# Quantised weight rounded inside the attention's pair loop, row sums on VectorE, query/key/value weights loaded by pair, and a second feed-forward product by tokens

## The diff under test

In p0 the weight is no longer rounded: VectorE takes the rows' sums of X, ScalarE the squares, and only the weight's first two chunks and the query/key/value weights of two pairs are loaded. The rounding goes on in pa in 24 parts (three for each chunk), one behind every second query/key group and behind every group of values, from the first pair on: the maximum and the scale; the two rounding steps; the eight transposes on TensorE and the copy. Each chunk is stored by itself, and the next loads of the weight and of the pairs' weights are issued as work goes on. In pc5 the second product now has the hidden features as the stationary operand (128 tokens at a time) and w2 as the moving one, accumulates eight token tiles in all eight PSUM banks over four slices of w2, and VectorE adds each 128x512 result straight into X with the row sum in the same instruction; the copy to SBUF and the transposes are gone. ScalarE takes the squares of a half's rows behind that half. In the second layer the addition of the spilled residual is done at the start of the stage.

```diff
-    iK, iKT, iV, iVT, iAT = [sb("inv%d" % i, [128, 512], F32, stA) for i in range(5)]
+    INVB = sb("INVB", [128, 2560], F32, stA)
+    iK, iKT, iV, iVT, iAT = [INVB[:, i * 512:(i + 1) * 512] for i in range(5)]
...
-    FWS = tuple(sem["fw%d" % i] for i in range(4))
-    pst = ExitStack()
-    WQB = AE3
-    psW = [ps("psW%d" % i, [128, 1024], BF16, pst) for i in range(2)]
+    FWS = (sem["fw0"], sem["fw1"])
+    WQS = (sem["wqs0"], sem["wqs1"])
+
+    def wrow(c):
+
+        return INVB[:, (c % 2) * 1024:(c % 2 + 1) * 1024]
+
+    def load_fw(sp, c):
+        sp.dma_start(out=wrow(c), in_=fw[c * 128:(c + 1) * 128, :]).then_inc(FWS[c % 2].h, 16)
+
     with nc.Block("p0") as block:
         @block.sync
         def _(sp):
             for q in range(4):
                 sp.dma_start(out=X[:, q * 4096:(q + 1) * 4096].rearrange("p (t d) -> p t d", t=4),
                              in_=by_tile(x_in)[:, q * 4:(q + 1) * 4]).then_inc(XIN[q].h, 16)
-            for dst, src in ((IDB, c_idb), (IDF, c_idf), (CG, c_g), (CEYE, c_eye[:, 0:512]),
+            for dst, src in ((IDB, c_idb), (CG, c_g), (IDF, c_idf), (CEYE, c_eye[:, 0:512]),
                              (ONEF, c_onef), (ONEB, c_oneb)):
                 sp.dma_start(out=dst[:, :], in_=src).then_inc(sem["consts"].h, 16)
-            for q in range(4):
-                sp.dma_start(out=XNFM[:, q * 4096:(q + 1) * 4096].bitcast(F32).rearrange("p (c n) -> p c n", c=2),
-                             in_=by_chunk(fw)[:, 2 * q:2 * q + 2]).then_inc(FWS[q].h, 16)
-            sp.wait_ge(*sem["wqe"].at(NCH))
-            sp.dma_start(out=by_chunk(wqs), in_=QK[:, :].rearrange("p (c n) -> p c n", c=NCH)).then_inc(sem["wqs"].h, 16)
-            sp.dma_start(out=wss.rearrange("o (c p) -> p (o c)", p=128), in_=ROWS[:, 8:16],
-                         allow_slow_non_contiguous=True).then_inc(sem["wqs"].h, 16)
+            load_fw(sp, 0)
+            load_fw(sp, 1)
 
         @block.gpsimd
         def _(g):
             g.wait_ge(*XIN[3].dma(1))
-            for p in range(4):
-                load_qkv(g, p)
+            load_qkv(g, 0)
+            load_qkv(g, 1)
 
         @block.scalar
         def _(s):
             s.wait_ge(*sem["czcol"].at(1))
-            ln_act(s, lambda tt: XIN[tt // 4].dma(1))
+            ln_squares(s, XTMPF[:, 0:1024], lambda tt: XIN[tt // 4].dma(1))
+            ln_sqrt(s)
 
         @block.vector
         def _(v):
             v.memset(CZCOL[:, 0:1], 0.0)
             v.memset(CZCOL[:, 1:2], EPS * 1024.0 * 1024.0).then_inc(sem["czcol"].h)
-            for c in range(NCH):
-                w = XNFM[:, c * 2048:(c + 1) * 2048].bitcast(F32)
-                if c % 2 == 0:
-                    v.wait_ge(*FWS[c // 2].dma(1))
-                v.reduce_max(out=ROWS[:, c:c + 1], in_=w, axis=AX.X, apply_absolute_value=True)
...
-            ln_dve(v, False)
-
-        @block.tensor
-        def _(t):
-            t.wait_ge(*sem["consts"].dma(6))
-            for c in range(NCH):
...
-    pst.close()
-    ln_close(False)
+            for tt in range(NTT):
...
+    psB = psI[:, :].bitcast(BF16)
+    WQB = iAT.bitcast(BF16)
+
+    def wout(c):
+        return SOFT2[:, (c % 2) * 512:(c % 2 + 1) * 512].bitcast(BF16)
+
     with nc.Block("pa") as block:
+        @block.sync
+        def _(sp):
+            for c in range(NCH):
+                if c + 2 < NCH:
+                    sp.wait_ge(*sem["wq"].at(c + 1))
+                    load_fw(sp, c + 2)
+                sp.wait_ge(*sem["wqe"].at(c + 1))
+                sp.dma_start(out=by_chunk(wqs)[:, :, c * 128:(c + 1) * 128],
+                             in_=wout(c).rearrange("p (j n) -> p j n", j=NCH)).then_inc(WQS[c % 2].h, 16)
+            sp.dma_start(out=wss.rearrange("o (c p) -> p (o c)", p=128), in_=ROWS[:, 8:16],
+                         allow_slow_non_contiguous=True).then_inc(sem["wss"].h, 16)
+
         @block.gpsimd
         def _(g):
+            load_qkv(g, 2)
+            g.wait_ge(*sem["ev"].at(8))
+            load_qkv(g, 3)
             for p in range(4, NCH):
+                g.wait_ge(*sem["qa"].at((1, 3, 5, 7)[p - 4]))
                 load_qkv(g, p)
             g.wait_ge(*sem["vp"].at(32))
...
+            def weight_turn():
+
+                n = wslots["n"]
+                wslots["n"] += 1
+                if n < 24 and n % 3 == 2:
+                    c = n // 3
+                    t.wait_ge(*sem["wq"].at(c + 1))
+                    if c:
+                        t.wait_ge(*sem["wqe"].at(c))
+                    for j in range(NCH):
+                        m = t.transpose(psB[:, j * 128:(j + 1) * 128], WQB[:, j * 128:(j + 1) * 128], IDB[:, :])
+                    m.then_inc(sem["wqt"].h)
...
                 st = max(k - 1, 0)
                 if st:
                     t.wait_ge(*sem["inv_dve"].at(st + 1))
+                else:
+                    t.wait_ge(*sem["wqe"].at(NCH))
...
                     qk(p, i)
+                    if i % 2:
+                        weight_turn()
...
                     values(p, g)
+                    weight_turn()
...
-            s.wait_ge(*sem["wqs"].dma(2))
...
+            def weight_part():
+
+                n = wslots["n"]
+                wslots["n"] += 1
+                if n >= 24:
+                    return
+                c, w = n // 3, wrow(n // 3)
+                if n % 3 == 0:
+                    v.wait_ge(*FWS[c % 2].dma(c // 2 + 1))
+                    v.reduce_max(out=ROWS[:, c:c + 1], in_=w, axis=AX.X, apply_absolute_value=True)
+                    v.drain()
+                    v.tensor_scalar(out=ROWS[:, 8 + c:9 + c], in0=ROWS[:, c:c + 1], scalar1=1e-8, scalar2=1.0 / 127.0,
+                                    op0=ALU.max, op1=ALU.mult)
+                    v.drain()
+                    v.reciprocal(out=ROWS[:, 16 + c:17 + c], in_=ROWS[:, 8 + c:9 + c])
+                elif n % 3 == 1:
+                    v.drain()
+                    v.tensor_scalar(out=w, in0=w, scalar1=ROWS[:, 16 + c:17 + c], scalar2=MAGIC, op0=ALU.mult, op1=ALU.add)
+                    if c:
+                        v.wait_ge(*sem["wqt"].at(c))
+                    v.drain()
+                    v.tensor_scalar(out=WQB, in0=w, scalar1=-MAGIC, scalar2=None, op0=ALU.add, op1=ALU.bypass
+                                    ).then_inc(sem["wq"].h)
+                else:
+                    v.wait_ge(*sem["wqt"].at(c + 1))
+                    if c >= 2:
+                        v.wait_ge(*WQS[c % 2].dma(c // 2))
+                    v.tensor_copy(out=wout(c), in_=psB).then_inc(sem["wqe"].h)
...
+                if k == 0:
+                    for w in (WQS[0].dma(4), WQS[1].dma(4), sem["wss"].dma(1)):
+                        v.wait_ge(*w)
...
-            v.wait_ge(*sem["wqs"].dma(2))
             for p in range(NCH):
                 for i in range(8):
                     if i % 2:
                         qk_out(p, i)
+                        weight_part()
...
                     values_out(p, g)
+                    weight_part()
...
             else:
-                og = n % 16 - 8
-                g.dma_start(out=dst.rearrange("p (c n) -> p c n", c=32),
-                            in_=by_chunk(bw2[l])[:, :, og * 128:(og + 1) * 128]).then_inc(wab[n % 2].h, 16)
+                og, k = (n % 16 - 8) // 4, n % 4
+                g.dma_start(out=dst.rearrange("p (c n) -> p c n", c=NCH),
+                            in_=by_chunk(bw2[l])[:, 8 * k:8 * k + 8, og * 512:(og + 1) * 512]).then_inc(wab[n % 2].h, 16)
...
-        psF = [ps("dpsF%d" % i + L, [128, 512], F32, st) for i in range(2)]
-        psH = [ps("dpsH%d" % i + L, [128, 512], F32, st) for i in range(4)]
+        psF = [ps("dpsF%d" % i + L, [128, 512], F32, st) for i in range(8)]
         rds = (sem["rda"], sem["rdb"])
 
         def hid(hc, lo, n):
@@ -1457,12 +1490,9 @@
             o = (hc % 16) * 1024 + lo
             return buf[:, o:o + n]
 
-        def add(v, k):
-            half, og, tg = k // 16, k // 2 % 8, k % 2
-            xs = X[:, :].rearrange("p (t d) -> p t d", t=NTT)[:, half * 8 + tg * 4:half * 8 + tg * 4 + 4,
-                                                             og * 128:(og + 1) * 128]
-            v.wait_ge(*sem["w2t"].at(k + 1))
-            v.tensor_tensor(out=xs, in0=xs, in1=four(psF[k % 2][:, :]), op=ALU.add).then_inc(sem["w2a"].h)
+        def acc(i):
+
+            return psF[(i + 4) % 8]
 
         with nc.Block("pc5" + L) as block:
             @block.gpsimd
@@ -1472,19 +1502,26 @@
                     if k < 8:
                         g.wait_ge(*sem["h"].at(64 * half + 8 * (k + 1)))
                     else:
-                        g.wait_ge(*sem["w2"].at(16 * half + 2 * (k - 7)))
+                        g.wait_ge(*sem["w2"].at(8 * (8 * half + k - 7)))
                     ff_load(g, n)
 
             @block.tensor
             def _(t):
-                def turn(k):
-                    t.wait_ge(*sem["w2c"].at(k + 1))
```

(145 more changed lines are left out.)

1 line of the change is left out of this document (removed).

## The computation

```python
x = x + attn_a(layernorm(x), w_qkv, w_proj)      # 16 heads, 64 landmarks, iterative inverse
x = x + ffn(layernorm(x), weight, bias)          # quantised
x = x + attn_b(layernorm(x), ...)                # 2 layers
x = x + ffn(layernorm(x), weight, bias)

def ffn(x, weight, bias):
    amax_w = clip(max(abs(weight), axis=-1), 1e-8); w_scale = amax_w / 127
    w_q = clip(round(weight / w_scale), -128, 127)
    x_q, x_scale = the same per token of x
    return matmul(x_q, w_q.T) * x_scale * w_scale.T + bias

# in each of the 2 layers of attn_b, after softmax attention:
    hid = layernorm(x) @ w1 + b1                 # 1024 -> 4096
    hid = hid * sigmoid(1.702 * hid)
    x = x + hid @ w2                             # 4096 -> 1024
```

## The kernel as it stood

| | |
|---|---|
| time before, median of 3 | 3050.66 us |
| the profiled execution, its own time | 3050.54 us |
| its span on the slowest core | 3049.0 us |
| TensorE matmul busy | 2683.5 us (88%) |
| VectorE busy | 849.4 us (28%) |
| ScalarE busy | 1708.3 us (56%) |
| mean granted TensorE clock, all cores | 0.958 to 0.962 |

### Its profile

How to read it: one execution, slowest core, us unless ns; L and a number is a source line. 1 busy time by engine, 2 the same in 40 slices (tenths; PEclk the granted TensorE clock), 3 DMA queues, 4 the chain that set the end, 5 groups by cost and what they waited for, 6 DMA issues and landing times. The chain is left out here.

```text
span 3049.0 us, 59797 instructions; the slowest of 8 cores (3025.2 to 3049.0 us)
## 1 busy us (share of the span) xinstructions
PE 2683.5 (88%) x24176; PEld 1422.5 (47%) x24176; DVE 849.4 (28%) x1767; ACT 1708.3 (56%) x1916; POOL 229.1 (8%) x175
## 2 busy tenths in 40 slices
PE   0799967659999997899999959999997899999947
PEld 0467633245555554544444435555554454444423
DVE  3333355852222220410100252222220320100248
ACT  4321225659999999542032048999999453023034
POOL 1100002200000000001000100000000001101113
PEclk9999978879999999999999979999999999999979
DMA  9900012232111101146756721211101045755842
GB/s 216 70 2 2 2 29 63 104 39 33 26 23 26 26 12 29 18 66 69 73 77 72 70 32 29 33 23 25 24 18 29 1 83 70 76 75 70 108 120 104
DMA packets 268460, 157.74 MB, mean 52 GB/s; under 512 B 212512, under 2 KB 249632, under 8 KB 268064
## 3 DMA queue, kind: packets, MB, share of 16 engines
q0 software_dynamic: 242864, 92.28, 28.7%
q1 hardware_dynamic: 25328, 61.63, 6.5%
HBM read 214.71 MB, written 18.88 MB: 77 GB/s over the span
## 5 line engine op out<-in xcount | busy, mean ns | idle before, releaser
L1358 ACT ACTIVATE XTMPF<-cpsS_l,cNEGC 128x1024 bf16<-128x1024 f32 x1024 | 1043.5, 1148 | 4.6 <-PE cpsS_l L1317 3.5
L1502 PE MATMUL dpsH_l<-XNFM,WBUF 128*128 128x512 bf16 x2048 | 442.7, 379 | 3.5 <-PEq L1075 3.5
L1301 PE MATMUL cpsV_l<-cVB_l,XTMPF 128*128 128x65 bf16 x8192 | 416.7, 195 | 1.7 <-ACT XTMPF L1358 1.7
L1301 PEld LDWEIGHTS cpsV_l<-cVB_l,XTMPF 128*128 128x128 bf16 x8192 | 300.8, 98 | 219.1 <-issue 219.1
L1252 PE MATMUL cpsp_l<-XNFM,WBUF 128*128 128x512 bf16 x1024 | 309.9, 383 | 16.7 <-DMA WBUF<-bwq 16.7
L1502 PEld LDWEIGHTS dpsH_l<-XNFM,WBUF 128*128 128x128 bf16 x2048 | 200.2, 98 | 244.6 <-issue 3.9
L1529 ACT ACTIVATE BIG<-dpsH_l,cB1C 128x512 bf16<-128x512 f32 x128 | 87.8, 687 | 367.4 <-PE dpsH_l L1502 367.4
L1562 DVE COPY SOFT<-dpsH_l 128x512 f32<-128x512 f32 x64 | 44.3, 692 | 824.6 <-PE dpsH_l L1515 819.3
L1515 PE MATMUL dpsH_l<-BIG,WBUF 128*128 128x512 bf16 x1024 | 231.4, 379 | 4.1 <-ACT cHID_l L1529 4.1
L1515 PE MATMUL dpsH_l<-cHID_l,WBUF 128*128 128x512 bf16 x1024 | 231.5, 379 | 0.0
L1316 PE MATMUL cpsS_l<-cQAB_l,cKAB_l 64*128 64x512 bf16 x512 | 196.9, 385 | 18.9 <-ACT XTMPF L1358 18.6
(11 more groups left out here) (265 smaller groups left out, 2959.7 us busy)
## 6 DMA issues: line engine op xcount, KB each, us to landing
WBUF<-bw POOLq DMA_DIRECT2D x64, 1024.0 KB, 11.4
X<-x SPq DMA_DIRECT2D x4, 2048.0 KB, 18.8
spill<-X SPq DMA_DIRECT2D x16, 512.0 KB, 2.6
cKBA_l<-cKAB_l SPq DMA_DIRECT2D x32, 256.0 KB, 3.7
XTMPF<-spill SPq DMA_DIRECT2D x16, 512.0 KB, 4.3
y<-X SPq DMA_DIRECT2D x16, 512.0 KB, 2.6
XNFM<-fw SPq DMA_DIRECT2D x4, 1024.0 KB, 17.2
BIG<-wqkv POOLq DMA_DIRECT2D x16, 256.0 KB, 26.8
```

The costliest lines, as they stand in the source:

```text
L1301: m = t.matmul(psV[i // 4][:, (i % 4) * 65:(i % 4 + 1) * 65], ut(s)[:, i * 128:(i + 1) * 128], VB[h // 2 % 2][:, (h % 2) * 1040 + kb * 65: ...
L1358: sc.activation(out=ut(s), in_=psS[s % 2][:, :], func=AF.Exp, bias=CNEGC[:, c:c + 1], scale=0.125).then_inc(sem["exp"].h)
L1502: m = t.matmul(psH[k % 4][:, :], WBUF[:, o:o + 128], fm(c, half * 1024 + tg * 512, 512), start=(c == 0), stop=(c == NCH - 1))
```

## Timing with the edit

Faster: a run takes 2.6% less time than it did.

The changed kernel takes 0.974 of the time before (95% interval 0.972 to 0.977): 2967.9 and 2969.5 us in two runs, against 3045 to 3051 us in three runs of the kernel before. Some executions of every kernel here ran with one die (cores 0 to 3 or 4 to 7) at a lower granted clock and took longer; they are left out of all times and ratios that follow, and only where it is said are the cores of their other die read. The profiled execution spans 2968.0 us on its slowest core.

A forecast was written before the change was run, and what follows sets the result against it. It took p0 as bound by VectorE's weight chain, the pair loop by TensorE, and pc5 by TensorE with a serial tail. Sum: 3050 - 44 + 18 - 28 - 22 - 11 - 2 = 2961 us, between 2940 and 2988.

The forecast's parts named there:

- the first stage: p0: row sums and squares run side by side without the weight chain, so pa begins near 37 us; minus 44 us.
- the pair loop: Rounding comes back inside the loop: about 10 us of TensorE transposes and 8 us of waits; plus 18 us together.
- the feed-forward: pc5: transposes between products and most of the serial tails go; 63 us less (28, 22, 11 and 2).
- 64 transposed results: pc5: each turn delays TensorE's next product by 0.43 us; removing 64 of them saves 28 us.
- the serial ends of the two layers: pc5, behind the last product: layer 1's 29 us shrink to about 7, minus 22 us; layer 0's tail shrinks by about 11.
- the turns between the halves: pc5: the turn of the halves gives about 1 us each; minus 2 us in the sum.
- waits behind the values: Pair loop: VectorE lacks room behind the values, whose groups take TensorE about 2 us each; 8 us of waits.
- The way to a slower kernel: Pair loop: chunks land late, about 17 us each, VectorE's 33 us lie bare; 171 us for 18, 3114 us; slower: 0.01.

## Afterwards

### Why the prediction was right, and which of its terms were not

The time was forecast at 2961 us (2940 to 2988), faster by over 2% with a chance of 0.94; two runs took 2968 and 2970 us. The forecast was a sum of terms: 44 us less for the first stage, 18 us more in the pair loop, 63 us less in the feed-forward. Measured were 44 less, 28 more and 67 less (in sum 83, of which the span's median shows 80), so that the loop's 10 us are the largest error and the feed-forward's 4 us go against it.

**Main cause: the feed-forward of the second attention's layers.** The prediction took 63 us there: 28 for 64 transposed results that each held the next product up by 0.43 us, 22 and 11 for the serial ends of the two layers, and 2 for the turns between the halves. With this part alone put into the kernel before, the time fell to 0.979, from about 3045 to 2979 us: 66 us of the whole 80. Layer 0 became 29.3 us shorter and layer 1 37.3. Of that, the ends behind the last product shrank from 29 to 5.1 us in layer 1, and from 17.7 to 5.1 in layer 0, because squares and sums now follow each 128x512 result while TensorE is still at work; the rest (some 17 us in layer 0 and 14 in layer 1, where 15 each were forecast) is TensorE's stream without the transposes and the turn between the halves, which no run took apart. The matmuls themselves did not change: 379 ns each in both kernels. With the spilled residual added behind the results again in layer 1, its interval was 18 us longer (490.8 against 472.6 us), so that the larger part of that end was rows paced by loads of the spill. Terms and mechanism were right.

**The first stage (p0): the sum was right by luck, its steps were not.** The forecast let the next stage (pa) begin at 37 us, when the layer norm is done. It is done at 36.7, but pa began at 52: the barrier waits for GpSimd, whose drain lasts until the loads it has issued have landed (51.3 us). With these loads issued behind the barrier instead, pa began at 38 and the kernel took 2950 us, 0.970. What was missed there, 13 us in the median over the cores and 15 on the slowest, was made good by another thing that the forecast had not seen either: in the kernel before, TensorE stood still for 11 us in the middle of the transposes, and in the changed one it does not.

```profile
102.07 0.27 PE L534 MATMUL psS<-IDB,XTMPF 128*128 128x128 bf16 x2
113.37 0.80 PE L534 MATMUL psS<-IDB,XTMPF 128*128 128x128 bf16 x6 [11.02 <-issue]
```

These are TensorE's rows of the kernel before, while the twelve weight loads issued at the start of pa were under way; the trace has a single 16 KB instruction fetch in this time, at 111.0 us, 2.4 us ahead of the second row. The other cores show the same order: in the kernel before and in the one with the new feed-forward alone, 15 of 16 cores stop for 2.1 to 12.1 us in these transposes, each goes on behind the end of one such fetch (by 1.2 to 1.5 us on twelve of them, by 0.7 to 3.4 on three), and where the fetch came by 103 us the stop was 3.1 us at most. In all kernels with the new first stage the fetch finds TensorE at work, with no stop over 1.0 us. That the fetch is what TensorE waits for, and that the loads make it late, is still an inference from this order of events: no run changed the one without the other, and the kernel before also has a 2 MB store under way there. From the start to the first query/key group the median fell by 44 us, which is what was forecast, through one error of +13 us and one of -13.

**The pair loop: the term was too small and its largest part missing.** Forecast were 18 us for the rounding, 10 on TensorE and 8 of waits behind the values. The rounding cost 12 us in pairs 0 to 2 (87.7 to 99.8 us), less than that: TensorE's busy time there grew by 5 us (the 64 transposes took 5.3, where the prediction had priced each eight of them at 1.01 us from a row of p0), and its idle time by 7. Those waits stand ahead of the landmarks' products and of the rounding's own transposes, none ahead of a group of values. But pair 3 grew by 17 us: ahead of the inverse's first step VectorE waits for the store of the 1024 scales to land, 17.6 us in the trace, and TensorE idles 15.3 us. The forecast had no term for that wait, although the diff puts it there. With that wait moved behind the loop, pair 3 took 40 to 44 us instead of 54, and the loop was 10 to 14 us shorter. The store was in the kernel before too, where it took 26.8 us to land; it had been issued 39 us ahead of the first query/key group there, so that its wait lay under the transposes of pa. The Trainium skill, page "DMA: Bandwidth & Descriptors", section "Rules for kernel authors", says that a non-contiguous last dimension lowers to one descriptor per element; the trace agrees: in the 4 us around the last two stores the queue ran 2080 packets below 512 bytes for 0.27 MB, 1056 of them of 4 bytes. The 4 KB of scales took 17.0 us to land where the 256 KB chunk ahead of them took 8.3. The number of packets alone does not explain that: the last of the 4-byte packets ran 2.4 us behind the issue, and the landing was reported 14.6 us later; what fills this time the trace does not show.

**The way to a slower kernel** that the prediction named was 171 us in the loop: the eight weight chunks land late, 17 us each, and VectorE's 33 us of rounding lie bare. It did not happen: the chunks landed in 5.0 us (median; the 17 were those of a load of two chunks at once, in the crowded first stage), and most of VectorE's work stayed under TensorE's. Its longest single trace is TensorE waiting 2.6 us for the landmarks' copy behind a row maximum:

```profile
89.80 1.21 DVE L650 TENSOR_REDUCE ROWS<-INVB 128x1 f32<-128x1024 f32 x1
...
91.56 0.21 DVE L691 CAST KLB<-psM 128x64 bf16<-128x64 f32 x1
...
92.14 0.40 PE L436 MATMUL psM<-QK,KLB 64*64 64x128 bf16 x2 [2.59 <-DVE KLB L691]
```

**What stays open.** With both waits taken out, the loads moved behind the barrier and the scales' wait moved behind the loop, the kernel took 0.968, only 3 us less than with the loads alone, though the two effects are 14 us of time and 10 to 14 us of the loop by themselves. In pair 3 the wait for the store of the last weight chunk was up to 10.6 us in place of 7.4 on some cores, and on two others TensorE stopped for 5.4 us with no wait that the trace names. In layer 1's feed-forward 5 us came back: TensorE waited for weight slices, 3.6 to 6.8 us on six cores, while the loads of the spilled residual, which the change had moved to the start of that stage, ran beside them. The kernel before has no such wait in layer 1 and the changed one up to 3.2 us on three cores. That the early spill loads delay the slices was not tested.

### What to carry to other kernels

When work is taken out of the way of a barrier, list what else must have ended there: loads issued by GpSimd shortly ahead of it held the barrier until they landed, 15 us here, and were free only while another engine was slower. When a store's buffer is waited for, look at the landing time of the smallest and most scattered store and not at its bytes: 4 KB took 10 to 18 us, by core. When a term comes out right, check its steps too: the first stage's 44 us were the sum of two errors. And where the reduction over a result's rows can be attached to its eviction, an accumulation order that finishes row tiles one by one takes most of the serial end away: 29 us became 5.

### What the runs showed of the hardware that was not expected

- GpSimd's drain at the end of a stage ended 0.3 to 0.5 us behind the landing of its last load, in both kernels (75.0 after 74.5, 51.6 after 51.3 us); with no load issued in the stage its drain was over at 1.1 us, and the stage ended with the layer norm.
- TensorE stopped without a named wait for 11.0 us (kernel before) and for 5.4 us (both waits moved) in the middle of a run of matmuls. In the first case the transposes behind the stop read the same tiles as those ahead of it, and a single instruction fetch ran 2.4 us before it went on. In the kernel before the stop is 12.1 us on one core and 1.8 us on another, so it also makes cores differ: the first query/key group started between 108 and 121 us, and between 72 and 75 us in the changed kernel.
- The store of the 1024 scales (4 bytes each, scattered) landed 10 to 18 us behind its issue over the eight cores of the changed kernel, though on six of them its last packet had run within 3 us.
- The slices of w2 with rows of 1 KB in place of 256 bytes took the number of packets of the software queue from 242864 to 144560 for the same 92.28 MB, and its share of the DMA engines from 28.7% to 24.1%. That it moved no time here is likely, since the kernel before shows no wait of TensorE for these loads; no run tried it alone.
